# One fused conv-attention-MoE block: the next image's group normalisation moved into the tail of the image before, expert units moved beside the convolution taps, and the chunk loop reordered

## The chip, the cores and the metric

One Trainium2 chip, one core. The kernel is one launch over 16 images. The metric is device time in microseconds; before the change three runs took 6831.05, 6834.5 and 6834.95 (median 6834.5).

## The reference

For each image (192 channels, 32x32 = 1024 tokens):

```python
x = x + conv(_gn(x))                  # group norm (32 groups of 6 channels), then an SSD mixer
t = _to_tokens(x)
t = t + attn(_ln_t(t))                # 6 heads, causal, 1024 tokens
t = t + ffn(_ln_t(t))                 # 4 experts, top 2 gates, 192 -> 768 -> 192, gelu

# conv(u): in_proj; depthwise 3x3 convolution + silu on 448 channels; then a chunked scan over 8 chunks of 128 tokens
att = einsum('bcihn,bcjhn->bcijh', Ch, Bh) * Lmat * dt          # causal, Lmat = exp(differences of cumsum(dt*A))
y   = einsum('bcijh,bcjhp->bcihp', att, xc) + C * decay * previous_state     # state carried from chunk to chunk
out = (layernorm(y + D*x) * z) @ out_proj                        # _gn: (v - mean) / sqrt(var + 1e-5) per group
```

## The kernel before

All weights stay in SBUF. Each of the five engines runs its own instruction list in order and waits on semaphores. `front(it, experts)` is emitted twice on every engine: once for image 0 without experts, and once in a loop (`Fori`) for images 1 to 15. The MoE of image it-1 is not a stage of its own: it is cut into 48 units (two token halves x 4 experts x 6 hidden tiles of 128) that are strewn through the front of image `it`. A unit u is `up` on TensorE (5 matmuls of 512 columns, L1122), `gelu` on ScalarE (two activations, L919 and L920), `low_halves` on GpSimd (one subtraction, L839, which makes `h_lo`) and `down` on TensorE (5 matmuls, L1155 to L1160). After six units (one block k) `gate_row` spreads a row of gates and `add_outputs(k)` on VectorE (L503, L511) adds the block to `acc`; `down` of the next block waits for it. After the last block of a half, SyncE stores the half of `acc` (`store`), and `start_sum` of ScalarE, which writes the new image's residual into `acc`, waits until the store has landed (`out_sent`).

The order in PSUM is a table (`psum_plan`, 8 banks): a fill of a bank waits until the drainer of the fill before it in that bank has read it. The stages of one image, in order:

- Boundary. VectorE takes the sums of the image (`bn_stats`, L575); TensorE averages over groups with tiny matmuls by a matrix `group_mean` (L1204), which is loaded for each image into a corner of `x1` once `x1` is free; a square root on ScalarE (L947); VectorE applies it (L594); ScalarE rounds to the high part (L951, L952); VectorE makes the low part (L601, L603), which releases the projection. Units 0 to 5 and `spread_gates` (L522 to L527) lie in here.
- Projection and convolution. Seven column tiles m (0 to 2 and the narrow tile 3 are convolved, 4 to 6 are z) by two halves. ScalarE copies a tile into the padded `x_pad` (two buffers, so tile 2 waits until the taps of tile 0 are done); VectorE runs 9 taps per tile (L643, L645); `time_steps` 1 to 3 lie between the tiles. `add_outputs(0)` follows tile 0, units 6 to 11 stand on TensorE behind m = 2, `add_outputs(1)` follows tile 3. ScalarE applies `silu` to each convolved tile; the chunk loop starts with a transpose (`xt`, L1182) after the last `silu`.
- Chunk loop (c = 0 to 8). TensorE: `xt`, `decay`, `c4` of chunk c, then the output product `y` of chunk c-1 (L1261 to L1268), then `cb` and the three `d` of chunk c. VectorE: after `y(c-1)` the skip term (L666), the state (L669, L671), then the operands of chunk c (L678 to L689; L687 copies three columns of `decays`) and `att` (three products, L695). GpSimd makes the next `ramp` (L866) after `d`. Buffers `x_dt`, `x_w`, `c_dec`, `decays` are single.
- Layer norm, output projection, attention over 6 heads, not touched by the change.
- Tail. Eight additions of `t2` (L779), statistics, `rstd` with a square root on ScalarE after unit 45's gelu (L934), `t2n` (L783), `split3` (transposes L1182, high parts L941, low parts L564 and L568), `add_outputs(7)`, gate logits and softmax, `t2t` transposes, `start_sum`. Units 42 to 47 lie in here. Then the loop's branch.

Of the kernel before, what the change touches and what calls it, by code (L numbers as in the profile page):

```python
# [7 lines left out]
P = 128  # L8
# [60 lines left out]
def psum_plan():  # L69
# [6 lines left out]
    add(("gn_mean",), 3, "dve")  # L76
    add(("gn_var",), 3, "dve")
# [4 lines left out]
    for c in range(CH + 1):  # L82
        ring = 0
        if c < CH:
            add(("xt", c), 0, "dve")
            add(("decay", c), 1, "act")
            add(("c4", c), 5, "act")
        if c > 0:
            add(("y", c - 1), 2, "dve")
        if c < CH:  # L90
            add(("cb", c), 4, "dve")
            for g in range(G):
                add(("d", c, g), (3, 6, 7)[g], "act")
# [48 lines left out]
for c in range(CH):  # L142
    ORDER["dve"].remove(("xt", c))
    ORDER["dve"].insert(ORDER["dve"].index(("cb", c)) + 1, ("xt", c))
RANK = {n: i for who in ORDER for i, n in enumerate(ORDER[who])}
DVE_STEPS = 113

# [7 lines left out]
def hybrid_block(nc, images, ins, out):  # L155
    ctx = ExitStack()
    with ctx:
# [65 lines left out]
        chunk_dec = x1[:, 7, P + D_STATE + NH:P + D_STATE + NH + G]  # L223
        dt_tmp = x1[:, 0:2, :].rearrange("p a (b h) -> p (a b) h", h=NH).rearrange("p (k c) h -> p k c h", c=CH)
        group_mean = x1[:, 5:8, :].rearrange("p a b -> p (a b)")[:, 0:4 * P].rearrange("p (s m) -> p s m", s=2)
# [17 lines left out]
        x_dt = sb("x_dt", [P, NH, HEADDIM], F32, part)  # L243
        x_w = sb("x_w", [P, NH, HEADDIM], F32, part)
        c_dec = sb("c_dec", [P, G, P], F32, part)
        decays = sb("decays", [P, D_INNER + NH], F32, part)
# [20 lines left out]
        gates_s = sb("gates_s", [P, P], F32, part)  # L267
        part.close()
# [20 lines left out]

        def bank(name):  # L290
# [7 lines left out]
               "gn_stats": 1, "gn_sq": 1, "gn_root": 1, "xn_ready": 1, "xhi_ready": 1, "xhat_ready": 1,  # L298
               "dt_neg": 1, "dt_exp": 1, "dt_one": 1, "dt_log": 1, "da_ready": 1, "da_split": 1, "pad_zero": 1,
               "conv_done": CONV_TILES, "silu_done": CONV_TILES, "ramp_ready": 2 * CH, "rep_ready": CH, "sbd_ready": CH,  # L300
# [6 lines left out]
        FIRST = {"drained_act": PER["drained_act"], "drained_dve": PER["drained_dve"], "out_sent": 64,  # L307
# [78 lines left out]
        def _(sp):  # L386
# [19 lines left out]

            def residual(it):
# [17 lines left out]
            def load_means(it):  # L425
                sp.wait_ge(S["drained_act"], read(it, ("t2t", HALVES - 1, 1)))
                sp.dma_start(x1[:, 5:8, :].rearrange("p a b -> p (a b)")[:, 0:4 * P], ins["group_mean"]).then_inc(S["gm_in"], 16)

            sp.wait_ge(prepared, 1)
            sp.dma_start(x1[:, 5:8, :].rearrange("p a b -> p (a b)")[:, 0:4 * P], ins["group_mean"]).then_inc(S["gm_in"], 16)  # L430
            load_image(0)
            residual(0)
            if images > 1:
                load_next(0)
                load_means(0)
            if images > 2:
                with sp.Fori(1, images - 1) as it:
# [4 lines left out]
                    load_means(it)  # L442
# [9 lines left out]
        def _(dve):  # L452
# [77 lines left out]
            def front(it, experts):  # L530
# [39 lines left out]


                dve.wait_ge(S["x_in"], at(it, "x_in", PER["x_in"]))
                for s in range(2):
                    for n in range(HALVES):
                        last = v.bn_stats(gn_st[:, s, n, :], x_raw[:, s, half(n)])  # L575
                link(last, apart=True)
                for s in range(2):
                    last = v.bn_aggr(gn_mv[:, s, :], gn_st[:, s].rearrange("p a b -> p (a b)"))
                last.then_inc(S["gn_stats"], 1)
                dve.wait_ge(S["filled"], full(it, ("gn_mean",)))  # L580
# [962 lines left out]
```

## Time and profile before

| | |
|---|---|
| median of the runs | 6834.5 us |
| the profiled execution's own time | 6831.1 us, span 6829.3 us |
| mean granted TensorE clock | 0.935 |
| TensorE matmul busy | 5837.1 us, 85% |
| VectorE busy | 4090.8 us, 60% |
| ScalarE busy | 3583.9 us, 52% |
| GpSimd busy | 1494.9 us, 22% |

The last four rows of the table are section 1 of the page: time in which an engine had an instruction under way, as a share of the span. All times in the rows below are us from the span's start unless a column says ns. The rows below are of the end of image 4 and the start of image 5 (counted from 0).

### The profile page before, as it was taken

How to read it: one execution, taken by the hardware profiler on the slowest of the kernel's cores; microseconds unless marked ns; L12 is line 12 of the kernel's file. 1: busy time of each engine (PE TensorE's matmuls, PEld its weight loads, DVE VectorE, ACT ScalarE, POOL GpSimd, SP SyncE). 2: the span in 40 equal slices, each digit the busy share in tenths (PEclk: the TensorE clock that was granted, in tenths of full speed). 3: DMA queues.
4: the chain of work that ended last, by engine and by line, in shares of the span. 5: the costliest groups of instructions: out<-in, count | busy, mean ns of one | idle time of the engine just before them, and what ended most of it. 6: DMA issues, size and time to landing. Idle time of an engine off the chain costs nothing.

```text
span 6829.3 us, 106089 instructions
## 1 busy us (share of the span) xinstructions
PE 5837.1 (85%) x33712; PEld 4064.5 (60%) x33712; DVE 4090.8 (60%) x8329; ACT 3583.9 (52%) x6241; POOL 1494.9 (22%) x1252
## 2 busy tenths in 40 slices
PE   4788979889898888978889798897988889888898
PEld 3456556565656666566665666655656565666656
DVE  6556575565665647566565755657556566665752
ACT  2335555555555554545555555555555555555554
POOL 1002121221312212122131311212122121221214
PEclk9779999999998998989999999999989999899999
DMA  1000000000000000000000000000000000000000
GB/s 54 5 8 8 7 10 3 11 8 11 6 3 11 8 11 6 3 11 8 11 6 10 5 8 11 8 7 10 3 11 8 11 6 3 11 8 11 6 3 8
DMA packets 24088, 61.35 MB, mean 9 GB/s; under 512 B 5074, under 2 KB 5972, under 8 KB 23508
## 3 DMA queue, kind: packets, MB, share of 16 engines
q1 hardware_dynamic: 23508, 54.02, 2.6%
q8 instruction: 315, 5.16, 0.3%
q14 instruction: 265, 2.17, 0.1%
HBM read 41.42 MB, written 12.58 MB: 8 GB/s over the span
## 4 chain that ended last, share of the span: by engine, by line
PE 57%; DVE 24%; issue 10%; ACT 6%; DMA 1%; DVEq 1%; SPq 0%; POOL 0%; ACTq 0%; POOLq 0%
PE h_ps L1122 10%; DVE xs L645 9%; PE front_ps L1386 6%; PE front_ps L1122 5%; PE front_ps L1182 4%; PE front_ps L1370 4%; PE h_ps L1357 3%; PE front_ps L1399 3%; PE front_ps L1261 2%; PE front_ps L1316 2%; PE front_ps L1264 2%; PE y_ps L1155 2%; PE y_ps L1159 2%; PE y_ps L1160 2%; PE y_ps L1156 1%
## 5 line engine op out<-in xcount | busy, mean ns | idle before, releaser
L839 POOL TENSOR_TENSOR h_lo<-h_raw,h_hi 128x512 fp32r<-128x512 f32 x768 | 1004.8, 1313 | 4277.6 <-ACT h_hi L920 4277.6
L1122 PE MATMUL h_ps<-ffn_in,w 128*128 128x512 f32 x3840 | 1106.4, 423 | 126.9 <-issue 48.6
L919 ACT ACTIVATE h_raw<-h_ps,b 128x512 f32<-128x512 f32 x768 | 528.9, 689 | 784.2 <-PE y_ps L1160 426.2
L1122 PEld LDWEIGHTS h_ps<-ffn_in,w 128*128 128x128 f32 x3840 | 744.6, 202 | 328.7 <-ACT h_hi L920 64.6
L930 ACT ACTIVATE probs<-front_ps 128x512 f32<-128x512 f32 (+3 forms) x1152 | 506.7, 489 | 558.0 <-PE front_ps L1373 371.8
L740 DVE TENSOR_REDUCE mx<-h_ps 128x1 f32<-128x512 f32 (+1 forms) x960 | 493.2, 553 | 411.2 <-PE h_ps L1357 258.5
L645 DVE SCALAR_TENSOR_TENSOR xs<-x_pad,conv_w,xs 128x1024 f32<-128x1024 f32 (+1 forms) x512 | 650.6, 1271 | 18.3
L920 ACT ACTIVATE h_hi<-h_ps,b 128x512 fp32r<-128x512 f32 x768 | 525.0, 684 | 0.0
L1386 PE MATMUL front_ps<-probs,ones 128*32 128x512 f32 (+3 forms) x2304 | 503.0, 515 | 0.0
L1386 PE MATMUL front_ps<-probs,v_tok 128*32 128x512 f32 (+3 forms) x2304 | 503.0, 515 | 0.0
L1370 PEld LDWEIGHTS front_ps<-q_t,k_t 98*128 98x128 f32 x1152 | 217.7, 197 | 415.2 <-ACT probs L930 252.9
L1370 PE MATMUL front_ps<-q_t,k_t 98*128 98x512 f32 (+3 forms) x1152 | 434.3, 431 | 21.3 <-ACT probs L930 21.3
L1122 PE MATMUL front_ps<-x_hat,w_in 128*128 128x512 f32 x1120 | 321.9, 445 | 104.0 <-ACT x_pad L966 77.9
L1357 PE MATMUL h_ps<-k_t,q_t 96*128 96x512 f32 (+1 forms) x960 | 333.6, 411 | 43.1 <-DVE k_t L733 27.8
L919 ACT ACT_TABLE_LOAD x181 | 232.2, 1283 | 246.7 <-PE h_ps L1122 183.0
L1182 PE MATMUL front_ps<-ident,xs 128*128 128x128 f32 x768 | 139.7, 309 | 249.9 <-ACT xs L975 131.5
L1122 PEld LDWEIGHTS front_ps<-x_hat,w_in 128*128 128x128 f32 x1120 | 239.7, 218 | 172.3 <-ACT x_pad L966 85.0
L1159 PE MATMUL y_ps<-h_lo,w 128*128 128x512 f32 x768 | 315.3, 411 | 27.4 <-POOL h_lo L839 27.4
L1155 PE MATMUL y_ps<-h_hi,w 128*128 128x512 f32 x768 | 315.4, 411 | 8.9 <-DVE acc L511 8.9
L503 DVE SCALAR_TENSOR_TENSOR y_ps<-y_ps,b,gate_rows 128x512 f32<-128x512 f32 x256 | 181.3, 754 | 218.1 <-PE y_ps L1160 215.6
L1156 PE MATMUL y_ps<-h_hi,w 128*128 128x512 f32 x768 | 307.0, 400 | 0.0
L1157 PE MATMUL y_ps<-h_hi,w 128*128 128x512 f32 x768 | 305.8, 398 | 0.0
(246 smaller groups left out, 11779.7 us busy)
## 6 DMA issues: line engine op xcount, KB each, us to landing
x_raw<-x_dram SPq DMA_DIRECT2D x16, 512.0 KB, 3.6
x_raw<-x_dram SPq DMA_DIRECT2D x32, 256.0 KB, 4.8
x_res<-x_dram SPq DMA_DIRECT2D x16, 512.0 KB, 3.6
out_dram<-acc SPq DMA_DIRECT2D x32, 256.0 KB, 2.0
x<-group_mean_dram SPq DMA_DIRECT2D x16, 256.0 KB, 2.6
x_res<-x_dram SPq DMA_DIRECT2D x16, 256.0 KB, 4.2
out_dram<-acc SPq DMA_DIRECT2D x32, 128.0 KB, 2.3
w_raw<-w_dram SPq DMA_DIRECT2D x4, 768.0 KB, 4.7
```

The costliest lines, as they stand in the source:

```text
L645: last = v.scalar_tensor_tensor(conv_sum, win, w, conv_sum, ALU.mult, ALU.add)
L740: v.reduce_max(mx[:, k:k + 1], bank(("max", h, k))[:, 0:n], AXX).then_inc(S["drained_dve"], 1)
L839: p.tensor_tensor(h_lo[:, u % 2, :], h_raw[:, u % 2, :], h_hi[:, u % 2, :].bitcast(F32), ALU.subtract).then_inc(S["h_lo_ready"], 1)
L919: s.activation(h_raw[:, u % 2, :], up_ps(u), ACT.Gelu, bias=b1[:, col:col + 1])
L920: s.activation(h_hi[:, u % 2, :], up_ps(u), ACT.Gelu, bias=b1[:, col:col + 1]).then_inc(S["h_hi_ready"], 1)
L930: s.activation(dst, src, func, **kw).then_inc(S["drained_act"], 1)
L1122: last = mm(dst, l, r, start=start and i == 0, stop=stop and i == 4)
L1155: mm(y, w[:, 0:P], h_hi[:, h, :], start=ht == 0, stop=False)
L1159: mm(y, w[:, 0:P], h_lo[:, h, :], start=False, stop=ht == HT - 1)
L1357: last = mm(ps[:, 0:n], q_t[0:3 * AD, h % 2, tok(t)], k_t[0:3 * AD, h % 2, c0:c0 + n], start=True, stop=not diagonal)
L1370: last = mm(ps[:, 0:n], k_t[0:3 * AD + 2, h % 2, tok(t)], q_t[0:3 * AD + 2, h % 2, c0:c0 + n], start=True, stop=not diagonal)
L1386: last = mm(o[r:r + AD, :], w, probs[:, k % 4, 0:n], start=k < 3, stop=k in (4, 10, 11), skip_group_check=True)
```

## The change

Five parts. (1) Group normalisation of image it+1 is done in the tail of image it (`more` is false for the last image): its sums stand between the `t2` additions, its averages on TensorE between units 44, 45 and 46, its square root behind that of the layer norm (both now ahead of the gelu of unit 45), its high part behind `split_high("split3")`, its low part ahead of `add_outputs(7)`. `group_mean` gets a buffer of its own and is loaded with the image. (2) Units 0 to 5 leave the boundary: three units now follow each of the projection tiles m = 0 to 3 on TensorE. (3) `gates_across` follows tile 0, `spread_gates` stands ahead of the taps, `add_outputs(0)` moves from behind tile 0 to behind tile 1 and its `time_steps`. (4) In the chunk loop, `d` and `cb` of chunk c come ahead of `y(c-1)`; `x_dt`, `x_w`, `c_dec`, `decays` are double; the operands of chunk c+1 are made ahead of the wait for `y(c)`; the state comes ahead of the skip term and has a semaphore of its own; the copy of three columns is gone. (5) The last image is emitted by itself behind the loop.

```diff
# VectorE, tail
+                    if more and 2 <= c < 6:
+                        last = gn_sums(it + 1, (c - 2) // 2, c % 2)
+                if more:
+                    link(last, apart=True)
+                    gn_means(it + 1)
                 row_stats(t2, "t2")
+                if more:
+                    gn_squares(it + 1, link)
                 rstd(ln_mv[:, :, 1], ln_mv[:, :, 0], 2)
...
+                if more:
+                    gn_apply(it + 1, link)
                 split_low("split3", ffn_in)
+                if more:
+                    gn_low(it + 1)
                 if experts:
                     add_outputs(it, 7)
# VectorE, rstd: ahead of the wait for the layer norm's root
+                    if k == 2 and more:
+                        gn_variance(it + 1)
                     dve.wait_ge(S["ln_root"], at(it, "ln_root", k + 1))
# VectorE, convolution
+                if experts:
+                    spread_gates(it)
                 dve.wait_ge(S["pad_zero"], at(it, "pad_zero", 1))
...
-                    if experts and m == 0:
-                        add_outputs(it, 0)
                     if m > 0:
                         time_steps(m)
+                    if experts and m == 1:
+                        add_outputs(it, 0)
# VectorE, chunk loop
+                def chunk_operands(c):
+                    dve.wait_ge(S["filled"], full(it, ("xt", c)))
...
+                    v.tensor_tensor(x_dt[:, c % 2], x_tok, dt_t[:, c, :].unsqueeze(2).to_broadcast([P, NH, HEADDIM]), ALU.mult)
+                    dve.wait_ge(reader(("decay", c)), read(it, ("decay", c)))
+                    link(v.tensor_tensor(w_dt, decays[:, c % 2, D_INNER:D_INNER + NH], dt_t[:, c, :], ALU.mult))
...
+                def chunk_out(c):
+                    dve.wait_ge(S["filled"], full(it, ("y", c)))
+                    ps = bank(("y", c))
+                    if c + 1 < CH:
+                        link(v.tensor_tensor(state[:], state[:], decays[:, c % 2, P - 1:D_INNER:P].unsqueeze(2).to_broadcast([P, G, HEADDIM]),
+                                             ALU.mult))
...
+                                        ALU.add).then_inc(S["state_ready"], 1)
...
+                chunk_operands(0)
+                chunk_probs(0)
+                for c in range(CH):
+                    if c + 1 < CH:
+                        chunk_operands(c + 1)
+                    chunk_out(c)
+                    if c + 1 < CH:
+                        chunk_probs(c + 1)
# ScalarE, projection
-                if experts:
-                    for u in range(4, HT):
-                        gelu(it, u)
-                    gate_row(it, 0)
+                first, second = (range(k * HT, (k + 1) * HT if experts else k * HT) for k in range(2))
                 act.wait_ge(S["pad_zero"], at(it, "pad_zero", 1))
                 projected(0)
+                for u in first[:3]:
+                    gelu(it, u)
                 projected(1)
-                units = range(HT, 2 * HT if experts else HT)
-                for u in units[:3]:
+                for u in first[3:]:
                     gelu(it, u)
+                if experts:
+                    gate_row(it, 0)
                 act.wait_ge(S["conv_done"], at(it, "conv_done", 1))
                 projected(2)
-                for u in units[3:]:
+                for u in second[:3]:
+                    gelu(it, u)
+                act.wait_ge(S["conv_done"], at(it, "conv_done", 2))
+                projected(3)
+                act.wait_ge(S["dt_neg"], at(it, "dt_neg", 1))
+                s.activation(dt_tmp[:, 1], dt_tmp[:, 0], ACT.Exp).then_inc(S["dt_exp"], 1)
+                for u in second[3:]:
                     gelu(it, u)
                 if experts:
                     gate_row(it, 1)
                 silu(0)
...
# ScalarE, chunk loop
+                    out_of(("decay", c), decays[:, c % 2], bank(("decay", c))[:, 0:D_INNER + NH], ACT.Exp)
+                    out_of(("c4", c), c_b[c % 2], bank(("c4", c))[:, 0:P + D_STATE])
                     if c > 0:
-                        act.wait_ge(S["cdec_ready"], at(it, "cdec_ready", c))
...
+                        act.wait_ge(S["filled"], full(it, ("y", c - 1)))
                     for g in range(G):
                         out_of(("d", c, g), att[:, g * HPG:(g + 1) * HPG, :],
...
-                            act.wait_ge(reader(("y", c - 1)), read(it, ("y", c - 1)))
+                            act.wait_ge(S["state_ready"], at(it, "state_ready", c))
# ScalarE, tail
-                gelus(42, 43, 44, 45)
+                gelus(42, 43, 44)
                 root(2)
-                gelus(46, 47)
+                if more:
+                    gn_root(it + 1)
+                gelus(45, 46, 47)
                 if experts:
                     gate_row(it, 7)
                 split_high("split3", ffn_in)
+                if more:
+                    gn_high(it + 1)
# TensorE, projection
+                    if experts:
+                        if m == 0:
+                            gates_across(it)
+                        if m == 2:
+                            finish(it, 0)
+                        if m == 4:
+                            finish(it, 1)
+                        for u in range(3 * m, 3 * m + 3 if m < 4 else 0):
                             unit(it, u)
# TensorE, chunk loop: d and cb of chunk c now stand here, ahead of y(c-1)
+                        if c > 0:
+                            pe.wait_ge(S["att_ready"], at(it, "att_ready", c * G))
+                        pe.wait_ge(reader(("c4", c)), read(it, ("c4", c)))
+                        mm(bank(("cb", c))[:, 0:P], bc_t[r:r + D_STATE, cols], c_b[c % 2][r:r + D_STATE, 0:P], start=True, stop=True).then_inc(S["filled"], 1)
# TensorE, tail
                 piece(ups=[44], downs=[42])
+                if more:
+                    pe.wait_ge(reader(("t2", CH - 1)), read(it, ("t2", CH - 1)))
+                    gn_mean(it + 1)
                 piece(ups=[45], downs=[43])
+                if more:
+                    gn_var(it + 1)
                 piece(ups=[46], downs=[44])
# SyncE: the matrix of means is loaded with the image
             def load_next(it):
                 sp.wait_ge(S["drained_dve"], read(it, ("o_tok", AH - 1)))
                 load_image(it + 1)
+                load_means()
```

## Rows read from the trace of the kernel before

**Rows 1.** The page, chain that ended last, shares by engine.

```profile
PE 57%; DVE 24%; issue 10%; ACT 6%; DMA 1%; DVEq 1%; SPq 0%; POOL 0%; ACTq 0%; POOLq 0%
```

**Rows 2.** Timeline: start, duration, engine, line, operation, count, [idle before, releaser]; tail and boundary.

```profile
2096.57 0.69 ACT L919 ACTIVATE h_raw<-h_ps,b 128x512 f32<-128x512 f32 x1 [1.00 <-PE y_ps L1160]
...
2102.42 1.09 PE L1182 MATMUL front_ps<-ident,v_tok 128*128 128x128 f32 x8
...
2105.61 1.32 ACT L941 ACTIVATE ffn_in<-front_ps 128x512 fp32r<-128x512 f32 x2 [0.92 <-PE front_ps L1182]
...
2108.72 1.42 DVE L503 SCALAR_TENSOR_TENSOR y_ps<-y_ps,b,gate_rows 128x512 f32<-128x512 f32 x2 [0.99 <-PE y_ps L1160]
...
2116.44 0.60 ACT L930 ACTIVATE acc<-front_ps 128x512 f32<-128x512 f32 x1 [3.10 <-DMA out_dram<-acc]
...
2116.72 4.14 PE L1122 MATMUL h_ps<-ffn_in,w 128*128 128x512 f32 x10 [3.38 <-issue]
...
2120.07 2.47 DVE L575 BATCH_NORM_STATS2 gn_st<-x_raw 128x6 f32<-128x512 f32 x4 [3.44 <-issue]
...
2126.43 1.34 PE L1204 MATMUL front_ps<-gn_mv,x 128*128 128x1 f32 x8
...
2133.03 0.27 DVE L522 CAST gates_t<-front_ps 32x128 fp32r<-32x128 f32 x1
...
2133.88 0.68 DVE L527 TENSOR_TENSOR gates_t<-gates_s,chunk_pick 64x512 fp32r<-64x512 f32 x1
...
2138.21 1.05 ACT L952 ACTIVATE x_hat<-x_raw 128x1024 fp32r<-128x1024 f32 x1
...
2139.37 1.23 DVE L601 TENSOR_TENSOR x_hat<-x_raw,x_hat 128x1024 fp32r<-128x1024 f32 x1 [4.80 <-ACT x_hat L952]
...
2145.21 0.75 DVE L643 TENSOR_SCALAR xs<-x_pad,conv_w 128x1024 f32<-128x1024 f32 x1 [3.38 <-ACT x_pad L930]
```

**Rows 3.** Timeline of VectorE's taps and of the first transpose behind them.

```profile
2146.00 10.53 DVE L645 SCALAR_TENSOR_TENSOR xs<-x_pad,conv_w,xs 128x1024 f32<-128x1024 f32 x8
...
2159.92 14.15 DVE L645 SCALAR_TENSOR_TENSOR xs<-x_pad,conv_w,xs 128x1024 f32<-128x1024 f32 x8
...
2194.80 0.90 PE L1182 MATMUL front_ps<-ident,xs 128*128 128x128 f32 x3 [8.67 <-ACT xs L975]
```

**Rows 4.** Line L645 over the span: duration ns min/median/max.

```profile
L645 DVE SCALAR_TENSOR_TENSOR xs<-x_pad,conv_w,xs x512: 750/1285/2272, 83.5 to 6358.1; 128x1024 f32<-128x1024 f32 x128, 128x512 f32<-128x512 f32 x43
```

**Rows 5.** Windows: stretch, us, busy (count) PE, PEld, DVE, ACT, POOL; PEclk, DMA, GB/s.

```profile
2160.60:2194.70 34.10, 21.05 (x81) 15.73 (x80) 32.88 (x37) 22.76 (x34) 6.25 (x4) 0.86 0.00 1
...
2116.00:2120.00 4.00, 3.29 (x8) 2.61 (x9) 0.56 (x3) 2.24 (x4) 0.00 (x0) 0.63 0.12 16
```

**Rows 6.** The page, costliest groups: ScalarE's table loads (count, busy, mean ns).

```profile
L919 ACT ACT_TABLE_LOAD x181 | 232.2, 1283 | 246.7 <-PE h_ps L1122 183.0
```

**Rows 7.** Timeline of the chunk loop, one period and its end.

```profile
2211.13 1.55 POOL L866 TENSOR_SCALAR_AFFINE_SELECT ramp<-da_hi 128x1536 fp32r<-128x1536 f32 x1 [3.74 <-PE y_ps L1284]
...
2211.60 1.11 DVE L687 COPY x<-decays 128x3 f32<-128x3 f32 x1
...
2216.49 0.86 DVE L666 SCALAR_TENSOR_TENSOR xs<-xs,skip_d,front_ps 128x128 f32<-128x128 f32 x3 [1.54 <-PE front_ps L1268]
...
2218.16 1.16 ACT L1017 ACTIVATE state_bd<-state 32x96 f32<-32x96 f32 x4
...
2219.34 1.09 ACT L930 ACTIVATE att<-y_ps 128x512 f32<-128x512 f32 x2
...
2220.55 1.87 DVE L695 TENSOR_TENSOR att<-att,h_ps 128x512 f32<-128x512 f32 x3
...
2223.96 0.86 DVE L666 SCALAR_TENSOR_TENSOR xs<-xs,skip_d,front_ps 128x128 f32<-128x128 f32 x3 [1.54 <-PE front_ps L1268]
...
2260.10 0.86 DVE L666 SCALAR_TENSOR_TENSOR xs<-xs,skip_d,front_ps 128x128 f32<-128x128 f32 x3 [1.32 <-PE front_ps L1264]
```

**Rows 8.** Windows: one period of the chunk loop; columns as in rows 5.

```profile
2216.40:2223.90 7.50, 6.50 (x65) 4.63 (x61) 5.86 (x14) 3.62 (x9) 3.50 (x3) 1.00 0.00 0
```

More of the change, by code:

```diff
@@ L87, in psum_plan @@
             add(("c4", c), 5, "act")
+            for g in range(G):
+                add(("d", c, g), (3, 6, 7)[g], "act")
+            add(("cb", c), 4, "dve")
         if c > 0:
             add(("y", c - 1), 2, "dve")
[L90 to L93, printed above, removed]
     for c in range(CH):
@@ L528, in spread_gates, with gn_sums, gn_means @@
                                 chunk_pick[:].unsqueeze(2).to_broadcast([64, CPH, P]), ALU.mult).then_inc(S["gt_step"], 1)
-            def front(it, experts):
+            def gn_sums(nx, s, n):
+                if (s, n) == (0, 0):
+                    dve.wait_ge(S["x_in"], at(nx, "x_in", PER["x_in"]))
+                return v.bn_stats(gn_st[:, s, n, :], x_raw[:, s, half(n)])
+            def gn_means(nx):
+                for s in range(2):
+                    last = v.bn_aggr(gn_mv[:, s, :], gn_st[:, s].rearrange("p a b -> p (a b)"))
+                last.then_inc(S["gn_stats"], 1)
@@ L531, in front @@
+            def front(it, experts, more):
                 n_step = [0]
@@ new lines, in chunk_probs @@
+                def chunk_probs(c):
+                    cb_m = bank(("cb", c))[:, 0:P]
+                    dve.wait_ge(reader(("cb", c)), read(it, ("cb", c)))
+                    for g in range(G):
+                        dve.wait_ge(reader(("d", c, g)), read(it, ("d", c, g)))
+                        a = att[:, g * HPG:(g + 1) * HPG, :]
+                        v.tensor_tensor(a, a, cb_m.unsqueeze(1).to_broadcast([P, HPG, P]),
+                                        ALU.mult).then_inc(S["att_ready"], 1)
@@ L897, in _ @@
             front(0, False)
+            if images > 2:
+                with pool.Fori(1, images - 1) as it:
+                    front(it, True)
             if images > 1:
-                with pool.Fori(1, images) as it:
-                    front(it, True)
+                front(images - 1, True)
             for k in range(BLOCKS):
@@ L993, in front @@
                 silu(0)
[L994 to L995 removed]
                 silu(1)
[L997 removed]
+                for m in range(4, CONV_TILES + G):
                     projected(m)
@@ L1102, in front @@
                 start_sum(1)
-            front(0, False)
+            gn_root(0)
+            gn_high(0)
+            front(0, False, images > 1)
+            if images > 2:
+                with act.Fori(1, images - 1) as it:
+                    front(it, True, True)
             if images > 1:
-                with act.Fori(1, images) as it:
-                    front(it, True)
+                front(images - 1, True, False)
             for k in range(BLOCKS):
@@ L1176, in finish, with front @@
                     down(nx, u)
-            def front(it, experts):
+            def front(it, experts, more):
                 def transposed(name, pieces):
```

290 lines of the change are left out of this document (128 added, 162 removed).

## The prediction, made before the result was known

> **What bounds the kernel now.** I read the chain of waits first. TensorE carries 57% of it and VectorE 24% [rows 1], so no single engine bounds the span; the limit changes from stage to stage, and the change touches three of them. For these I read the timeline of one image's end and the next image's start.
>
> Boundary: the chain runs from `add_outputs(7)` on VectorE (2108.72) into the store; ScalarE's `start_sum` begins when the store has landed (2116.44, released by the DMA). TensorE and VectorE meanwhile pass the loop's branch, 3.4 us of "issue" each. Then come the sums, averages, root, high and low parts, and the first tap starts at 2145.21 [rows 2]. TensorE works at half its rate here: ten matmuls in 4.14 us, granted clock 0.63 over that stretch [rows 2, 5].
>
> Convolution: from the first tap to the first transpose of the chunk loop is 2194.80 - 2145.21 = 49.6 us; VectorE is busy nearly all of it, and TensorE waits 8.67 us at its end for the last `silu` [rows 2, 3, 5].
>
> Chunk loop: 2223.96 - 2216.49 = 7.47 us a chunk. TensorE is busy for 6.50 of it and VectorE for 5.86, so neither is full: after `y` VectorE makes the operands, and only then can `y` of the next chunk start [rows 7, 8].
>
> **The boundary, step by step.** I move the times of the image shown and compare with its first transpose at 2194.80.
>
> 1. Tail. TensorE gets two groups of averages (1.34 us at half rate, so about 0.8 here), VectorE four sums (2.47) and some 2-element work [rows 2]. The sums lie in VectorE's gaps between the `t2` additions and cost me about 0.5 us. But the group's variance is read before VectorE goes on to the layer norm's root, and unit 45's gelu now stands behind both roots. I put the second average at 2098.2 (unit 44 and `down(42)`, average, unit 45 and `down(43)`, average); both roots are done at 2098.7; a table load is 1.28 [rows 6]; gelu 45 starts at 2100.0 instead of 2096.57. Units 46 and 47 follow it through `down` and `h_lo`: `split3` starts at 2104.2 instead of 2102.42, ScalarE's high parts, behind gelu 47 and the gate row, 2.25 us late [rows 2].
> 2. Ahead of `add_outputs(7)` now stand the high parts of x (two of 1.05) and the low parts (two of 1.23). The second pair of `split3` high parts ends at 2106.93 + 2.25 = 2109.2, the high parts at 2111.2, the low parts at 2113.7: `add_outputs(7)` is 5.0 us later than its 2108.72, and so are store and `start_sum`: 2121.4 [rows 2]. What covered the low parts is gone; the loop's branch is hidden behind the store.
> 3. Tile 0 of the projection needs bank 0, which `start_sum`'s second copy frees at about 2122.7. Its ten matmuls, behind 7 us of idling, I cost at the half rate, 4.2 us; then `gates_across` (0.3) and `spread_gates` (from 2133.03 to 2134.56 before, 1.5), which had lain beside ScalarE's work and is now in front of the taps. First tap: 2129.0, that is 16.2 us earlier [rows 2].
> 4. The convolution gets longer. Eight undisturbed taps take 10.53 us; the eight beside which four `h_lo` ran took 14.15 [rows 3, 5], and no tap alone exceeds 2.27 against a median of 1.285 [rows 4]: each `h_lo` costs VectorE (14.15 - 10.53) / 4 = 0.9 us. Before, four of twelve ran there; now all twelve do. Tiles 0 and 1 with six of them: 2 x 11.3 + 5.4, `time_steps(1)` 1.0, `add_outputs(0)` 2.6: VectorE is there at 2160.6. `down(6)` waits for that, gelu 8 for `down(6)`, and behind gelu 8 ScalarE has in order the narrow tile, an Exp, gelus 9 to 11, a gate row, two silus, six z copies, the Ln and two silus. Of ScalarE's 22.76 us in the stretch before [rows 5] all but one tile's copies (1.1) is in that list: 21.7. Waits I add: 1.3 for `down(6)`, 1.8 for `h_lo` and `down` of unit 9, 2.0 for z copies that TensorE paces: 26.8, so the first transpose is at 2187.4. VectorE itself would be done at 2160.6 + 11.3 + 0.8 + 6.8 + 5.4 = 2184.9.
>
> Gain: 2194.8 - 2187.4 = 7.4 us at each of 15 boundaries, 111 us. Bounds: taps that lose nothing to `h_lo` and a ScalarE list that keeps up give 2129.0 + 49.6 = 2178.6, a gain of 16; all of it lost is 0, and the third rival goes below.
>
> **The chunk loop, step by step.** From the end of `y(c-1)`: ScalarE's first exp 0.65, `state_bd` 1.16, two exps 1.09, with VectorE's state (0.45) hidden beside the first; VectorE's last `att` of 1.87/3; together 3.8 with the handovers. Then `cb` (0.4) and `y(c)` (2.5, as before): 6.85 us instead of 7.47 [rows 7]; TensorE's own 6.50 is the floor [rows 8]. The operands of the next chunk (2 us) fit beside `cb` and `y`. The dropped copy was worth up to 1.1 us of VectorE [rows 7]. Six periods give 6 x 0.62 = 3.7. The last has no `cb` and a shorter VectorE list: 1.5 more. Lost: `y(0)` now waits behind `ramp(1)`, `d(1)` and `cb(1)`: 2.65 later. Net 2.6 us for each of 16 images, 41 us. Bounds: at the floor 6 x 0.97 + 1.5 - 2.65 = 4.7.
>
> The other bound comes from `ramp`. In the row of the copy, 3 columns take 1.11 us beside a `ramp` operation that ends at 2212.68, and the copy ends within 0.03 us of it [rows 7]; in the new order the state product and the product for `w_dt`, with both inputs in SBUF, run when `ramp` runs. I take 0.3 us as held, since `ramp` starts earlier too and its second half ends about when `y` does; held for 1.55, a whole operation [rows 7], the period is 6.85 + 1.25 = 8.1, and the loop loses 7 x 0.63 + 2.65 - 1.5 = 5.6 us an image. By the Trainium skill ("SBUF — State Buffer", section "Who interferes with whom") a VectorE instruction with two SBUF inputs contends with a GpSimd instruction that reads SBUF, and the second to issue waits until the first is done; by that rule the state product waits for what is left of the `ramp` operation, which speaks against the new order. The copy's row agrees; that it holds for the state product no row here shows.
>
> **Sum.** 6831.1 (the profiled execution's own time) - 111 - 41 = 6679. The median of the runs is 3.4 us above that execution, so 6682. Start-up and the last image's experts are unchanged; that the last image is emitted by itself I cost at nothing, since TensorE's 3.4 us at the branch are spent as before and now lie under the store.
>
> **Rivals.**
> - The taps hide the units better than I think: contention is met in waits, and the gain at a boundary is 14: 6834.5 - 210 - 60 = 6565. For it: VectorE would end 2.5 us ahead of ScalarE in my sum. Against: the 0.9 us was measured on four in a row.
> - `ramp` holds the state product in each chunk: the boundary gains 111 and the loop loses 16 x 5.6 = 90: 6813. For it: the copy's row. Against: `ramp` starts as soon as `d` is done, and `d` moves ahead of `cb` and `y`.
> - Slower: TensorE's clock stays at its lower level in the convolution. Place: from `down(6)` on. Tiles 3 to 6, units 9 to 11 and the closing `down`s are 18.4 us at the full rate and 36.8 at half; with 5 us of Ln and silus behind the last z copy the first transpose comes at 2161 + 36.8 + 5 = 2203, 8 us late: 6834.5 + 15 x 8 - 41 = 6914. It decides from a granted clock of about 0.58 in that stretch on (the loop's gain then eaten too). For it: 0.63 behind the 3.4 us gap, and TensorE now idles 7 us before tile 0 and 3 us before `down(6)`. Against: 0.86 over the same stretch before, with a gap of 4 us in it [rows 5].
> - The stretch does not give: the twelve units cost as much beside the taps as they did before them (boundary 1, loop 0 to 2): 6834.5 - 15 - 0 to 32, 6787 to 6820.
>
> **Chances.** Forecast (gains of 90 to 220 us) 0.66; better 0.08; `ramp` holds 0.09; little left 0.08; slower 0.09. The forecast's own range is 6612 to 6745. For 8 in 10 I reach up over the `ramp` case and half of the next, and down to half of the better one: 6590 to 6815 leaves out 0.04 below and 0.13 above. 0.2% (14 us) is about what separates a change from none here. Faster 0.87 (forecast, better, `ramp`, half of little left), same 0.04 (the other half), slower 0.09.
>
> **What would show it.** First tap after a store's landing: 8 us (2129.0 against 2121.4); first tap to first transpose 58 us; about twelve taps an image above 2 us; `start_sum` 17.2 us after `split3`'s first transpose (14.0 before [rows 2]); chunk period 6.85 with `state_bd` 0.7 us behind `y`. I am wrong if VectorE, not ScalarE, releases the first transpose, if the period stays above 7.4, or if the granted clock from `down(6)` on is under 0.7.

## The result, and the profile after

The changed kernel takes 6772.7 us (median of five runs, 6769.5 to 6776.0) against 6834.5: a ratio of 0.9916, 95% interval 0.9901 to 0.9930. By the medians it gains 62 us where I had forecast 152; the ratio gives 57, as it takes in all five runs of before, one of which took 6805.8 us. The size of the gain is wrong by a factor of 2.5. The time lies outside the forecast's own range (6612 to 6745); the wide range (6590 to 6815) holds it only because it was drawn up over rivals that did not occur, which is luck. The profiled execution of after spans 6774.0 us at a granted clock of 0.923, that of before 6829.3 at 0.935: the new kernel works at a lower mean clock. In the page of after the chain that ended last has more of TensorE and less of VectorE than in [rows 1]:

```profile
PE 61%; DVE 18%; issue 9%; ACT 8%; DMA 1%; POOL 1%; ACTq 0%; DVEq 0%; SPq 0%; POOLq 0%
```

I cut both traces into the same stretches, by the start times of the same instructions in every image (the first `t2` addition, the first tap, the first transpose of the chunk loop, the first instruction of the first and of the last skip term), and summed each stretch over the images of the profiled executions (55 us apart):

| sum over the images, after minus before, us | predicted | measured |
|---|---|---|
| first `t2` addition to first tap (15 boundaries) | -16.2 x 15 = -243 | -238 |
| first tap to first transpose | +8.8 x 15 = +132 | +189 |
| first transpose to first skip | +2.65 x 16 = +42 | +41 |
| first skip to last skip | -5.2 x 16 = -83 | -67 |
| last skip to the next first `t2` addition | 0 | +17 |
| ahead of the first and behind the last of these | 0 | +3 |
| sum | -152 | -55 |

So two things are missing: 57 us in the convolution, and 33 us in the chunk loop (16) and behind it (17). Here is the boundary of images 4 and 5 in the timeline of after (start, duration, engine, line, operation, count, idle before and its releaser), the stretch of [rows 2, 3]:

```profile
2073.76 0.36 DVE L821 TENSOR_TENSOR x<-front_ps,x 128x192 f32<-128x192 f32 x1 [1.82 <-PE front_ps L1188]
...
2090.12 0.69 ACT L974 ACTIVATE h_raw<-h_ps,b 128x512 f32<-128x512 f32 x1
...
2094.38 1.10 PE L1263 MATMUL front_ps<-ident,v_tok 128*128 128x128 f32 x8
...
2103.72 1.42 DVE L496 SCALAR_TENSOR_TENSOR y_ps<-y_ps,b,gate_rows 128x512 f32<-128x512 f32 x2
...
2111.53 0.60 ACT L994 ACTIVATE acc<-front_ps 128x512 f32<-128x512 f32 x1 [3.19 <-DMA out_dram<-acc]
...
2112.75 4.57 PE L1188 MATMUL front_ps<-x_hat,w_in 128*128 128x512 f32 x10 [3.96 <-ACT acc L994]
...
2118.93 0.74 DVE L671 TENSOR_SCALAR xs<-x_pad,conv_w 128x1024 f32<-128x1024 f32 x1
2119.71 13.25 DVE L673 SCALAR_TENSOR_TENSOR xs<-x_pad,conv_w,xs 128x1024 f32<-128x1024 f32 x8
...
2133.66 15.06 DVE L673 SCALAR_TENSOR_TENSOR xs<-x_pad,conv_w,xs 128x1024 f32<-128x1024 f32 x8
...
2150.98 1.28 DVE L504 TENSOR_TENSOR acc<-y_ps,acc 128x512 f32<-128x512 f32 x2
...
2152.41 0.76 PE L1221 MATMUL y_ps<-h_hi,w 128*128 128x512 f32 x1 [7.06 <-DVE acc L504]
...
2154.68 4.03 PE L1188 MATMUL front_ps<-x_hat,w_in 128*128 128x512 f32 x10
...
2178.74 0.26 DVE L653 TENSOR_TENSOR dt_t<-dt_t,x 128x96 f32<-128x96 f32 x1 [3.71 <-ACT x L1058]
...
2181.91 0.90 PE L1263 MATMUL front_ps<-ident,xs 128*128 128x128 f32 x3 [5.43 <-ACT xs L1029]
```

Up to the first tap everything is as worked out. Behind it, read tile 1's taps: 15.06 us for eight, so longer than the 14.15 of before with four `h_lo` beside them [rows 3]. Then `down(6)`: TensorE has idled 7.06 us for `add_outputs(0)`, and runs at half rate when it comes back (0.63 us a matmul at L1222 instead of 0.39, ten in 4.03 instead of 2.5). The windows of that stretch (columns as in [rows 5]) have the granted clock; 0.50 is the lower of its two levels, 1.2 of 2.4 GHz:

```profile
2144.00:2148.00 4.00, 1.35 (x5) 0.79 (x5) 3.93 (x3) 1.03 (x2) 3.63 (x2) 0.98 0.00 0
2148.00:2152.00 4.00, 0.00 (x0) 0.00 (x0) 3.90 (x9) 0.00 (x0) 0.00 (x0) 0.50 0.00 0
2152.00:2156.00 4.00, 3.59 (x9) 2.85 (x10) 3.89 (x5) 1.02 (x2) 0.00 (x0) 0.50 0.00 0
2156.00:2160.00 4.00, 4.00 (x15) 3.19 (x14) 3.93 (x3) 2.25 (x7) 1.71 (x1) 0.74 0.00 0
...
2152.40:2181.90 29.50, 23.31 (x86) 17.79 (x86) 24.92 (x29) 21.65 (x32) 6.17 (x4) 0.85 0.01 1
```

The clock falls while TensorE does nothing, and is back some 6 us after its first matmul. The end of the chunk loop, timeline and windows of after, with one of its periods ahead (VectorE's state product; the stretch of [rows 7]):

```profile
2205.00 0.26 DVE L720 TENSOR_TENSOR state<-state,decays 128x96 f32<-128x96 f32 x1 [0.20 <-PE front_ps L1348]
...
2211.96 0.26 DVE L720 TENSOR_TENSOR state<-state,decays 128x96 f32<-128x96 f32 x1 [0.21 <-PE front_ps L1348]
...
2241.85 0.48 PE L1341 MATMUL front_ps<-c_dec,state_bd 128*128 128x128 f32 x2 [2.11 <-DVE att L712]
...
2250.61 1.54 PE L1263 MATMUL front_ps<-ident,xs 128*128 128x128 f32 x6 [2.50 <-ACT y_tok L994]
```

```profile
2241.00:2245.00 4.00, 2.78 (x26) 1.66 (x30) 2.00 (x4) 1.72 (x5) 0.00 (x0) 0.80 0.00 0
2245.00:2249.00 4.00, 3.11 (x19) 2.08 (x11) 0.86 (x3) 1.38 (x2) 0.00 (x0) 0.77 0.03 6
2249.00:2253.00 4.00, 2.39 (x11) 1.91 (x12) 1.87 (x4) 2.92 (x6) 1.27 (x1) 0.65 0.58 190
2253.00:2257.00 4.00, 3.92 (x20) 2.93 (x20) 3.27 (x14) 3.34 (x6) 0.00 (x0) 0.92 0.00 0
```

A period is 6.96 us instead of 7.47. The last output product waits 2.11 us, the y transposes (those of the loop's output) wait 2.50, and the clock lies between 0.65 and 0.92 for 16 us.

### The profile page after: what moved, and what is told of

It is laid out like the page before. It is cut to its first block, busy times and chain, and to the rows that moved or that the text cites. A ratio compares the mean times of both kernels' runs of the same rounds, so it can differ in the third digit from the quotient of the medians.

```text
span 6774.0 us, 104961 instructions
## 1 busy us (share of the span) xinstructions
PE 5885.6 (87%) x33712; PEld 4055.5 (60%) x33712; DVE 4239.1 (63%) x8201; ACT 3529.3 (52%) x6210; POOL 1581.9 (23%) x1252
## 3 DMA queue, kind: packets, MB, share of 16 engines
q14 instruction: 258, 2.11, 0.1%
## 4 chain that ended last, share of the span: by engine, by line
PE 61%; DVE 18%; issue 9%; ACT 8%; DMA 1%; POOL 1%; ACTq 0%; DVEq 0%; SPq 0%; POOLq 0%
PE h_ps L1188 10%; PE front_ps L1188 8%; PE front_ps L1452 6%; DVE xs L673 6%; PE front_ps L1263 4%; PE front_ps L1436 4%; PE h_ps L1423 3%; PE front_ps L1465 3%; PE front_ps L1341 2%; PE front_ps L1382 2%; PE front_ps L1344 2%; PE y_ps L1221 2%; PE y_ps L1225 2%; PE y_ps L1226 2%; PE y_ps L1222 2%
## 5 line engine op out<-in xcount | busy, mean ns | idle before, releaser
L895 POOL TENSOR_TENSOR h_lo<-h_raw,h_hi 128x512 fp32r<-128x512 f32 x768 | 1086.1, 1419 | 4134.7 <-ACT h_hi L975 4134.5
L1188 PE MATMUL h_ps<-ffn_in,w 128*128 128x512 f32 x3840 | 1077.1, 414 | 87.7 <-ACT h_hi L975 51.2
L1188 PEld LDWEIGHTS h_ps<-ffn_in,w 128*128 128x128 f32 x3840 | 722.1, 197 | 287.5 <-ACT h_hi L975 79.7
L673 DVE SCALAR_TENSOR_TENSOR xs<-x_pad,conv_w,xs 128x1024 f32<-128x1024 f32 (+1 forms) x512 | 726.0, 1418 | 18.2
L800 DVE RECIPROCAL o_rec<-front_ps 128x8 f32<-128x8 f32 x96 | 20.0, 208 | 461.7 <-PE front_ps L1465 461.7
L1222 PE MATMUL y_ps<-h_hi,w 128*128 128x512 f32 x768 | 305.1, 397 | 0.0
```

Of the source, the lines that this page charges most:

```text
L673: last = v.scalar_tensor_tensor(conv_sum, win, w, conv_sum, ALU.mult, ALU.add)
L895: p.tensor_tensor(h_lo[:, u % 2, :], h_raw[:, u % 2, :], h_hi[:, u % 2, :].bitcast(F32), ALU.subtract).then_inc(S["h_lo_ready"], 1)
L1188: last = mm(dst, l, r, start=start and i == 0, stop=stop and i == 4)
```

## The experiments

Theories: A, the order: `add_outputs(0)` behind tile 1 starves TensorE, and ScalarE's list behind `down(6)` then ends last. B, GpSimd's subtractions hold the taps. C and D, the granted clock, in that stall (C) and around the chunk loop (D). All ratios are against the kernel before, which ran beside each of them (medians 6834 to 6837 us); the changed kernel's is 0.9916. Lengths of a stretch are medians over the images, of the profiled execution, unless a sum over the images is named.

### The convolution

**No low halves by GpSimd.**

```diff
-                    p.tensor_tensor(h_lo[:, u % 2, :], h_raw[:, u % 2, :], h_hi[:, u % 2, :].bitcast(F32), ALU.subtract)
+                    cols = slice(0, 8) if u < 2 * HT else slice(0, 512)
+                    last = p.tensor_tensor(h_lo[:, u % 2, cols], h_raw[:, u % 2, cols], h_hi[:, u % 2, cols].bitcast(F32), ALU.subtract)
+                    if u < 2 * HT:
+                        last = p.memset(h_lo[:, u % 2, 8:512].bitcast(F32), 0.0)
+                    last.then_inc(S["h_lo_ready"], 1)
```

> The changed kernel, but for the units 0 to 11 GpSimd subtracts only 8 of the 512 columns of h_lo and sets the rest to zero (their low halves are left out); every wait stands. Theory B (VectorE's taps are held while GpSimd reads two operands): the taps over 2 us go, tiles 0 and 1 take 10.5 us each instead of 13.3 and 15.1, add_outputs(0) ends about 7 us earlier, and the first tap to first transpose falls by about 7 us, 15 x 7 = 105 less, 6668, unless the chunk loop's first matmuls then run longer at half clock, as in the run with the sum inside tile 1, where 3.9 of 4.3 us went that way: then 6720 to 6760. If the holds are not GpSimd's doing, the taps stay and the time lies within 10 us of 6773.

This kernel leaves out most of twelve low halves an image. Measured: 6617.5 us, ratio 0.9679 (0.9667 to 0.9692). First tap to first transpose is 53.1 us, 9.8 less than 62.9, where I had expected 7. The taps' line in the changed kernel and in this one (ns min/median/max), then this one's timeline:

```profile
L673 DVE SCALAR_TENSOR_TENSOR xs<-x_pad,conv_w,xs x512: 750/1285/2273, 84.4 to 6303.4; 128x1024 f32<-128x1024 f32 x128, 128x512 f32<-128x512 f32 x43
```

```profile
L673 DVE SCALAR_TENSOR_TENSOR xs<-x_pad,conv_w,xs x512: 750/1285/1332, 84.3 to 6152.4; 128x1024 f32<-128x1024 f32 x128, 128x512 f32<-128x512 f32 x43
...
2081.89 10.53 DVE L673 SCALAR_TENSOR_TENSOR xs<-x_pad,conv_w,xs 128x1024 f32<-128x1024 f32 x8
...
2107.35 0.47 PE L1225 MATMUL y_ps<-h_hi,w 128*128 128x512 f32 x1 [0.16 <-DVE acc L504]
```

No tap is longer than 1.33 us any more, and TensorE's wait ahead of `down(6)` is 0.16 us: the held taps had made the sum late. The twelve subtractions cost 9.8 us an image, and taking them away is worth 155 us, more than the whole change. (The units' low halves also come sooner here, as GpSimd has less to do; that part isn't separated.) The sum stands behind tile 1 here as in the changed kernel, so the order alone (theory A) doesn't starve TensorE: it does so with the held taps in front of it. By the Trainium skill ("SBUF — State Buffer", section "Who interferes with whom") a VectorE instruction with two SBUF inputs contends with a GpSimd instruction that reads SBUF, not with one that only writes it. The traces agree on both halves: the subtractions of 512 columns held taps to 2.27 us, and beside the `memset` of 504 columns no tap took over 1.33.

**The low halves by VectorE.** All the work is done here; GpSimd's loop for units 0 to 11 is gone.

```diff
+SCHED = {(0, 2): [0], (0, 3): [1], (0, 5): [2], (1, 1): [3], (1, 3): [4], (1, 4): [5], (1, 7): ['sum', 6], (2, 0): [7], (2, 1): [8], (2, 5): [9], (2, 6): [10], (2, 7): [11]}
...
+                    for job in SCHED.get((m, t), ()) if experts else ():
+                        if job == "sum":
+                            add_outputs(it, 0)
+                        else:
+                            low_half(job)
```

`between(m, t)` with this loop is called behind tap t of tile m, and `low_half(u)` is GpSimd's subtraction on VectorE with the same two waits.

> The changed kernel with the low halves of units 0 to 11 made by VectorE itself, one between two taps at places where the unit's high half is long there (GpSimd makes none of them), and add_outputs(0) behind the eighth tap of tile 1. Theory B (GpSimd's 12 subtractions hold the taps for 9.8 us per image): VectorE pays 12 x 0.55 = 6.6 us for its own subtractions, no tap is longer than 1.3 us, TensorE's down products of units 3 to 5 follow sooner, and the first tap to first transpose falls from 63.0 to 54 to 56 us: 15 x 8 = 120 less, about 6653, or about 6710 if the lower clock at the loop's start lasts longer for it (3.9 us per image in the run with the sum inside tile 1). If VectorE with 6.6 us more work is the bound: 6740 to 6773.

Measured: 6705.0 us, ratio 0.9809 (0.9796 to 0.9823). The stretch is 57.2 us, 5.8 less. A subtraction takes VectorE 0.69 us, not 0.55:

```profile
L667 DVE TENSOR_TENSOR h_lo<-h_raw,h_hi x180: 678/693/695, 461.8 to 6224.9; 128x512 fp32r<-128x512 f32 x180
```

12 x 0.69 = 8.3 us on VectorE's own list are cheaper than the twelve beside it, which cost VectorE 11.2 us an image in the changed kernel (9.1 of its taps, 2.1 of small operations of `time_steps(2)`). But this run also moves the sum, from behind `time_steps(1)` to behind the eighth tap of tile 1, and what that gives is not separated; the next run has an earlier sum alone. Summed over the images the stretch is 86 us shorter, and 16 of these are given back behind the chunk loop.

**The sum inside tile 1.**

```diff
+                        if experts and (m, t) == (1, 4):
+                            add_outputs(it, 0)
...
-                    if experts and m == 1:
-                        add_outputs(it, 0)
```

> The changed kernel (6772.7 us) with add_outputs(0) between the fifth and the sixth tap of tile 1 instead of behind time_steps(1). Theory A (order: the late sum leaves TensorE without work for 7.1 us ahead of down(6), at the lower clock, and ScalarE's list behind it ends last): the idle time ahead of down(6) goes, ScalarE's copies of tile 3 now wait only for tile 1's last tap, and the first tap to first transpose falls from 63.0 to about 57 us, so 15 x 5.7 = 86 us less: about 6687. Theory B (the held taps alone: VectorE sets the end): VectorE does the same taps and the same sums, held as often, so the end stays within 1 us per image: 6757 to 6773. Theory C (the clock alone): 1.1 us of down(6) and 1.5 us of tile 3's ten matmuls, 2.6 us per image: about 6734.

Measured: 6755.8 us, ratio 0.9883 (0.9867 to 0.9898): 17 us, not 86. The stretch is 58.6 us, 4.3 shorter of the 5.7 that theory A has, so the sum's place matters as long as the taps are held. But the first transpose to the first skip is 20.5 us in most images instead of 16.6, and takes 45 us back. Its windows:

```profile
2164.00:2168.00 4.00, 0.90 (x3) 0.50 (x3) 3.65 (x11) 3.91 (x4) 0.17 (x1) 0.53 0.01 2
...
2176.00:2180.00 4.00, 4.00 (x16) 3.49 (x15) 3.63 (x7) 0.81 (x2) 2.57 (x3) 0.50 0.00 0
2180.00:2184.00 4.00, 4.00 (x18) 2.33 (x17) 0.30 (x1) 0.00 (x0) 2.10 (x2) 0.50 0.00 0
2184.00:2188.00 4.00, 4.00 (x35) 2.86 (x35) 1.19 (x5) 1.13 (x3) 0.95 (x1) 0.50 0.01 4
2188.00:2192.00 4.00, 4.00 (x28) 2.83 (x27) 3.42 (x8) 2.24 (x7) 1.48 (x2) 0.99 0.00 0
```

The clock stays at its lower level through 12 us in which TensorE is busy all the time. In the changed kernel it is back 10 us after the first transpose, here after 21.

**Unused matmuls ahead of `down(6)`.**

```diff
+                if u == 8 and fill:
+                    pe.wait_ge(S["h_hi_ready"], prev(nx, "h_hi_ready", 8))
+                    for r in range(6):
+                        five(up_ps(u + 1), lambda w: w_1[:, w, 0:P], lambda a: ffn_in[:, a, half(0)], True)
                 if u % HT >= 2:
                     down(nx, u - 2)
```

> The changed kernel with 30 matmuls of 512 columns (6.8 us at full clock, overwritten by the next unit) ahead of down(6), where TensorE idles for 7.1 us. Theory C (the clock that falls in that stall costs): granted clock near 1.00 from 2144 to 2160 instead of 0.50 and 0.74, down(6) 1.2 instead of 2.3 us, tile 3's ten matmuls 2.5 instead of 4.0, ScalarE's list 2.6 us earlier: 15 x 2.6 = 39 less, about 6734. If the clock in this stretch costs nothing because ScalarE or VectorE wait for other things: 6768 to 6778. If the filler runs over the sum's end: up to 15 us more.

Measured: 6749.3 us, ratio 0.9874 (0.9858 to 0.9889). The stretch is 60.4 us, 2.5 less, where theory C has 2.6; its windows have the clock at 1.00 throughout:

```profile
2137.40:2141.40 4.00, 4.00 (x20) 3.29 (x18) 3.90 (x9) 0.00 (x0) 0.00 (x0) 1.00 0.00 0
2141.40:2145.40 4.00, 3.75 (x17) 2.78 (x16) 3.89 (x5) 1.87 (x4) 0.53 (x1) 1.00 0.00 0
```

36 us are gained in this stretch over the images; 13 of them are given back between the first transpose and the next image.

### The chunk loop

**The loop's part alone, and all but the loop's part.** The first kernel is the one before with part (4) of the change, the second the changed one without it.

> The kernel before with the chunk loop of the change alone (double buffers, state product ahead of the skips, the new order of TensorE and ScalarE); the group normalisation, the units and the sums stand as before. By step 4 of the prediction: 2.6 us per image x 16 = 41 less than before, a ratio of 0.994. By the two traces (loop 4.1 us shorter, the first y 1.8 us later, 1.6 us given back between the loop and the next image): 0.7 us per image, 11 us, a ratio of 0.998. If the 1.6 us behind the loop belong to the boundary and not to the loop: 2.3 us per image, 37 us, 0.9946.

> The changed kernel with the old chunk loop: the boundary's part of the change alone. If the loop's part is worth nothing, as on top of the kernel before (ratio 0.9995): 6763 to 6783, all of the measured gain is the boundary's. If the loop's part is worth the 41 us of step 4 once the boundary is changed: about 6814.

Measured: 6834.6 us, ratio 0.9995 (0.9982 to 1.0008), and 6773.9, ratio 0.9917 (0.9903 to 0.9931). The reordered loop is worth nothing on either boundary: all of the measured gain is the boundary's. Compared with the kernel without it, and summed over the images, the changed kernel has 44 us more from first transpose to first skip, 68 less from there to the last skip, and 25 more from there to the next `t2`.

**Unused matmuls at the loop's end**, in the changed kernel and in the one before.

```diff
+                        if c == CH:
+                            pe.wait_ge(S["cdec_ready"], at(it, "cdec_ready", CH))
+                            filler(9)
                         pe.wait_ge(reader(before(("y", b))), freed(it, ("y", b)))
...
+                    if c == 2:
+                        filler(10)
```

`filler(n)` issues n matmuls of 512 columns into a free half of `h_ps`, with `w_1` and `ffn_in` as operands; the second place is among the y transposes.

> The changed kernel with 9 unused matmuls ahead of the last output product (TensorE idles for 2.1 us there) and 10 between the second and the third y transposes (2.5 us idle). If the clock that falls to 0.57 at the loop's end and stays under 0.9 until the gated part costs the 1.0 us of the last period and the 1.6 us behind the loop: 16 x 2 = 32 less, about 6741. If TensorE is not what the end of the loop waits for, or the clock falls all the same: 6768 to 6780.

> The kernel before with the same 9 and 10 unused matmuls at the loop's end. The granted clock is 1.00 there without them. If the 47.6 us that they gave on the changed kernel are the new loop's own loss (its end leaves TensorE at the lower clock): a ratio of 0.999 to 1.001 here. If they would help any loop, and the new loop is truly worth nothing: 0.993.

Measured: 6725.1 us, ratio 0.9840 (0.9826 to 0.9853), and 6833.6, ratio 0.9999 (0.9989 to 1.0009). The windows of the changed kernel with them, over the loop's end:

```profile
2223.00:2227.00 4.00, 4.00 (x45) 2.74 (x37) 2.50 (x8) 1.87 (x6) 0.00 (x0) 1.00 0.01 4
2227.00:2231.00 4.00, 3.63 (x36) 2.32 (x36) 2.15 (x5) 0.94 (x2) 0.00 (x0) 1.00 0.00 0
2231.00:2235.00 4.00, 3.84 (x22) 2.97 (x22) 0.67 (x2) 3.37 (x6) 0.99 (x1) 1.00 0.56 188
```

The loop is 0.8 us shorter and the stretch behind it 2.2, and the kernel takes 48 us less. On the old loop the same matmuls change nothing in sum, but that run is no clean control: its trace shows two effects that cancel. Here are the last product of the kernel before, then the unused matmuls and the last product of this run, and then two windows, 88 us behind the loop in image 4, before and with the matmuls:

```profile
2257.64 0.49 PE L1261 MATMUL front_ps<-c_dec,state_bd 128*128 128x128 f32 x2 [1.90 <-DVE att L695]
...
2264.01 2.34 PE L1238 MATMUL h_ps<-ffn_in,w 128*128 128x512 f32 x9 [1.30 <-DVE c_dec L689]
2266.19 0.38 PE L1271 MATMUL front_ps<-c_dec,state_bd 128*128 128x128 f32 x2
...
1932.00:1936.00 4.00, 3.94 (x16) 1.52 (x16) 0.67 (x3) 0.75 (x3) 0.00 (x0) 0.59 0.00 0
...
1940.30:1944.30 4.00, 3.38 (x24) 1.60 (x27) 1.88 (x5) 1.91 (x4) 0.00 (x0) 1.00 0.01 4
```

On the old loop the nine stand in the way: they wait 1.30 us, run 2.2, and the loop is 1.5 us longer. Some 88 us behind it, in the attention, the clock falls in 13 of 16 images before, and in one with the matmuls, and the stretch behind the loop is 1.1 us shorter. The second effect is in the changed kernel's 2.2 us too: 1.5 of them lie within 10 us of the loop's end, the rest in the attention. So of the 48 us some 16 x (0.8 + 1.5) = 37 belong to the loop's end (an estimate from these medians). By the sums, first transpose to last skip takes 1012.2 us in the new loop with the matmuls and 1048.7 in the run without the loop's part: 36.5 us less, against the 41 of step 4. So the loop's gain was real and was lost at its end. The two gaps were not filled one by one.

**Unused matmuls ahead of the first transpose**, in the changed kernel (24), with the loop's part alone (32) and before (37).

```diff
+                filler(24)
                 pe.wait_ge(S["silu_done"], at(it, "silu_done", CONV_TILES))
```

> The changed kernel with 24 matmuls of 512 columns (5.5 us at full clock, result unused) between the last z tile and the chunk loop's first transpose, where TensorE idles for 5.4 us and the granted clock falls to 0.50. Theory D (the lower clock at the loop's start costs): granted clock near 1.00 from 2178 to 2192, the first x_dt to the first skip 11.5 to 12 us instead of 15.5, 15 x 3.5 = 53 less: about 6720. If TensorE doesn't set the first chunk's time: 6768 to 6778. If the clock falls all the same: 6773.

> The kernel before with the chunk loop of the change alone (ratio 0.9995), and 32 unused matmuls (7.3 us) ahead of the first transpose. Theory D (the loop's gain goes into its first chunk because that runs at half clock): the first chunk at full clock, and against the kernel before with the same filling the loop saves the 2.6 us per image of the prediction, 41 us. If the loop's own order costs what it saves at any clock: within 10 us of the kernel before with filling.

> The kernel before with 37 unused matmuls (8.4 us) ahead of the first transpose, where TensorE idles for 8.7 us. Theory D: granted clock near 1.00 from 2189 to 2206, some 4 us less per image, 15 x 4 = 60: a ratio of 0.991. If the clock of the first chunk costs nothing there: 0.999 to 1.001.

Measured: 6766.2 us, ratio 0.9902 (0.9889 to 0.9915), not to be told from the changed kernel's; 6834.3, ratio 0.9997 (0.9988 to 1.0007); and 6886.6, ratio 1.0071 (1.0051 to 1.0091), slower. Theory D fails as I had put it: the first chunk's clock isn't kept by work ahead of it. Windows of the changed kernel with the 24:

```profile
2165.00:2169.00 4.00, 3.79 (x18) 2.71 (x16) 3.64 (x9) 3.95 (x5) 0.05 (x1) 1.00 0.01 2
2169.00:2173.00 4.00, 1.67 (x12) 1.45 (x12) 1.98 (x4) 1.22 (x3) 4.00 (x5) 0.84 0.00 0
2173.00:2177.00 4.00, 4.00 (x10) 2.74 (x11) 1.20 (x3) 1.79 (x3) 1.23 (x2) 0.50 0.00 0
```

The filling ends, the chunk's first matmuls wait for GpSimd's copy and `ramp` (TensorE 1.67 of 4 us busy), and the clock falls there instead. In the kernel before with 37, it stands at 0.50 from 2209 to 2225, inside the loop; the loop grows by 3.0 us an image and the stretch behind it by 2.9. The comparison of the two loops under filling is thus confounded, and says nothing on the loop's worth.

**A version that joins both causes**: low halves on VectorE with the sum behind the sixth tap of tile 1, units 6 and 7 following it, and the filling at the loop's end.

> The changed kernel with the low halves of units 0 to 11 on VectorE (6705.0 with the sum behind the eighth tap of tile 1), the sum now behind the sixth tap, and the unused matmuls at the loop's end (47.6 us less on the changed kernel). If the two causes are apart from each other, their gains add: 6705 - 48 = 6657, and the sum's place takes TensorE's last 1.9 us of idle time ahead of down(6), so 1.5 us per image more, 23: about 6635. If the clock that is kept at the loop's end falls elsewhere instead: 6690 to 6705. If VectorE is the bound in the taps: 6657.

Measured: 6688.6 us, ratio 0.9786 (0.9772 to 0.9799), the best kernel here that does all the work, 84 us below the changed one. The two gains don't add in full: 16 us of 48. By the profiled executions (30 us apart; this one took the least time of its five) the loop and what lies behind it give 64 us, but the taps take 22 more and the first chunk 13. The sum's new place costs 1.6 us an image instead of saving 1.5: TensorE's small waits moved (1.78 us for unit 9's low half, 1.41 ahead of unit 11), and behind them the granted clock is 0.62 in the window from 2129 to 2133.

## Why the prediction was wrong, point by point

The steps come in the order of the prediction, and the sum missed in two of its terms. None of the three signs of being wrong that I had named appeared: ScalarE released the first transpose, the period is under 7.4, and the clock from `down(6)` on is 0.85.

1. Tail: right. From the first `t2` addition (2083.64 before, 2073.76 after) gelu 45 is 3.43 us later (predicted 3.43), `split3` 1.84 (1.8).
2. Ahead of the store: right. `add_outputs(7)` is 4.88 us later (5.0), `start_sum` 4.97 (5.0), and 17.15 us behind `split3`'s first transpose (17.2).
3. First tap: right. 61.57 us behind the first `t2` before, 45.17 after, 16.4 earlier (16.2); TensorE at half rate for tile 0 (4.57 us, priced 4.2).
4. Convolution: the step that failed, 58.4 us predicted, 63.0 measured. The price of a held unit was right (0.9 against 11.2 / 12 = 0.93: the taps were held for 136 us over 180 units, 0.76 each, and the small operations of `time_steps(2)` for 2.1 us an image). Mostly nine taps an image are above 2 us and not twelve, since the other holds fell on the narrow tile and on those small operations. Two terms were too small. I had six `h_lo` beside tiles 0 and 1, but `finish(0)` ends inside tile 1, units 6 and 7 follow it there, so eight ran and `add_outputs(0)` was done 33.3 us after the first tap instead of 31.6. And I had priced the wait of `down(6)` at 1.3 us, seeing 3 us of idle time and no lower clock behind it; from the sum's end to tile 3's last copy it took 7.5 us, 2.8 more than priced, since 7.06 us of idling bring the clock to 0.50. The run with filling gives 2.5 of these 2.8 back. From there to the first transpose the list of ScalarE took 22.1 us, as worked out, and ScalarE released it, as I had said.
5. Chunk loop: the second failure. `y(0)` was right (41 us against 42). The period is 6.96 (6.85), the last period saves 1.0 instead of 1.5, and I had taken what lies behind the loop as unchanged, a term of nothing without a reason, where it is 1 to 1.5 us longer an image. The gaps at the loop's end, of 2.1 and 2.5 us, and the clock behind them are most of that loss: with both filled, the loop is 0.8 us shorter and the 10 us behind it 1.5. The period's 0.11 us (11 us over the images) stay with the filling, which has 6.96 too, and their cause is open.
6. The rival by which `ramp` holds the state product fell, but barely. In most periods the second `ramp` operation ends 0.01 to 0.02 us after the product starts; in 16 of 112 it ends 0.25 us after, and there the product takes 0.36 us. I had written that it ends about when `y` does, and put 0.3 us as held; that they overlap by so little was luck, not worked out:

```profile
2203.46 1.55 POOL L919 TENSOR_SCALAR_AFFINE_SELECT ramp<-da_lo 128x1536 fp32r<-128x1536 f32 x1
...
L720 DVE TENSOR_TENSOR state<-state,decays x112: 257/258/364, 142.9 to 6366.8; 128x96 f32<-128x96 f32 x112
...
L694 DVE TENSOR_TENSOR x<-decays,dt_t x128: 158/1310/1318, 131.3 to 6364.0; 128x12 f32<-128x12 f32 x128
```

   The product for `w_dt` is held to 1.31 us, but beside `y`, and VectorE still idles 0.2 us before the state product, so it costs nothing. The copy in [rows 7], which I took as the sign of such holds, has one input and is no case of a product with two. The rival of a clock that stays low from `down(6)` on had the right place and the wrong extent: 0.50 for some 10 us, not for the stretch (0.85 over the 29.5 us to the first transpose).

The better rival's 60 us for the loop stands in no sum of the prediction (step 4 has 41, its bound 75). Beside the miscounted units and the period both failures have one form: I priced a wait by its length and left out what the idle TensorE costs when it resumes. What stays open is what decides how long the lower clock lasts in the first chunk: 10 us in the changed kernel, 21 with the sum inside tile 1, with nearly the same instructions behind the first transpose.

## What to carry to other kernels

Where work is moved beside another engine's, count what runs in the new place from the order of both lists, and look for the engine that now idles: waits of 2 to 7 us on TensorE were paid twice here, once as a wait and once as matmuls at half rate. A reordering that is worth nothing may be a gain that is lost one stage later; a few unused matmuls in the gap tell. The same matmuls in the unchanged kernel are a control only if its trace is read too: here they cost in one place and gave in another, and the time alone hid both. Where VectorE work with two inputs lies beside GpSimd's subtractions, compare what the holds cost VectorE (11.2 us an image here) with the same work on VectorE's own list (8.3).

## What I had not expected of the hardware

The clock was kept by filling a gap (1.00 in the windows, 48 us at the loop's end and 23 ahead of `down(6)`), but in the kernel before filling just ahead of a stretch of small matmuls with waits moved the half-rate stretch into the loop and cost 52 us. Filling a gap also changed whether the clock fell 88 us further on. And the hold goes both ways: a GpSimd subtraction of 8 columns takes 0.20 us by itself and 0.83 in the median, at most 1.16, while a tap runs.
